# An expert stage in 56 full and 23 half tiles, its first tiles laid into the last retention slots, results stored by partition, tile and choice

**Trace summary.** How to read it: one execution, slowest core, us unless ns; L and a number is a source line. 1 busy time by engine, 2 the same in 40 slices (tenths; PEclk the granted TensorE clock), 3 DMA queues, 4 the chain that set the end, 5 groups by cost and what they waited for, 6 DMA issues and landing times.

```text
span 648.4 us, 24494 instructions
## 1 busy us (share of the span) xinstructions
PE 540.0 (83%) x8812; PEld 469.8 (72%) x8812; DVE 433.9 (67%) x1312; ACT 332.5 (51%) x897; POOL 330.8 (51%) x367
## 2 busy tenths in 40 slices
PE   4877988799999999988599999999999999996000
PEld 3766766677777777776489999999999999996000
DVE  6856679799999999999324454455554554553576
ACT  5743655566666666666245545545545445444121
POOL 6630051577777777750026656665666656655000
PEclk9985699899999999998789999999999999999555
DMA  8600013772222222223037777777777777771897
GB/s 231 225 10 17 11 52 104 221 206 70 70 70 71 67 70 79 71 77 134 9 108 258 240 232 252 247 244 258 245 234 254 246 235 252 240 241 38 238 309 230
DMA packets 101730, 104.86 MB, mean 162 GB/s; under 512 B 13862, under 2 KB 87089, under 8 KB 101568
## 3 DMA queue, kind: packets, MB, share of 16 engines
q1 hardware_dynamic: 88672, 83.41, 41.1%
q0 software_dynamic: 8704, 17.06, 8.1%
q10 hardware_dynamic: 4320, 3.93, 1.9%
HBM read 34.16 MB, written 24.44 MB: 90 GB/s over the span
## 4 chain that ended last, share of the span: by engine, by line
PE 70%; ACT 8%; DVE 8%; issue 7%; DMA 4%; SPq 1%; POOL 1%; ACTq 0%; DVEq 0%; POOLq 0%
PE bank L1132 20%; PE bank L1141 20%; PE bank L998 6%; PE bank L1014 5%; ACT qz L494 4%; DMA work<-y_d 4%; PE bank L976 3%; PE bank L959 3%; PE bank L1033 3%; PE bank L985 3%; PE bank L1122 3%; ACT qk L488 2%; PE bank L932 1%; DVE bst L650 1%; PE bank L950 1%
## 5 line engine op out<-in xcount | busy, mean ns | idle before, releaser
L445 POOL DMA_INDIRECT y_d<-work,yi x144 | 140.4, 975 | 150.9 <-DVE work L864 118.4
L425 POOL DMA_INDIRECT xs_d<-work,posu x128 | 123.5, 965 | 56.7 <-issue 38.7
L1132 PE MATMUL bank<-work 128*128 128x256 f32 x576 | 139.3, 385 | 2.8 <-ACT work L612 2.4
L1141 PE MATMUL bank<-work 128*128 128x128 f32 x1152 | 140.9, 276 | 0.5 <-DVE work L858 0.5
L1141 PEld LDWEIGHTS bank<-work 128*128 128x128 f32 x1152 | 134.9, 192 | 0.8 <-DVE work L858 0.7
L858 DVE TENSOR_TENSOR work<-bank,work 128x256 f32<-128x256 f32 x72 | 30.6, 425 | 132.3 <-PE bank L1141 132.3
L1132 PEld LDWEIGHTS bank<-work 128*128 128x128 f32 x576 | 105.6, 193 | 15.2 <-issue 2.6
L612 ACT ACTIVATE work<-bank,work 128x256 f32<-128x256 f32 x288 | 112.8, 481 | 0.4 <-PE bank L1132 0.4
L605 ACT ACTIVATE work<-bank 128x256 f32<-128x256 f32 x72 | 27.7, 384 | 138.2 <-PE bank L1122 138.2
L494 ACT ACTIVATE qz<-bank,tab 128x256 f32<-128x256 f32 x128 | 50.2, 475 | 73.0 <-PE bank L985 73.0
L740 DVE TENSOR_TENSOR xall<-bank,tab 128x512 f32<-128x512 f32 x128 | 78.9, 676 | 0.0
(11 more groups left out here) (139 smaller groups left out, 793.2 us busy)
## 6 DMA issues: line engine op xcount, KB each, us to landing
work<-stagef SPq DMA_DIRECT2D x72, 578.0 KB, 3.5
work<-xs_d SPq DMA_DIRECT2D x72, 132.0 KB, 3.1
xall<-in_x SPq DMA_DIRECT2D x32, 256.0 KB, 3.6
work<-y_d SPq DMA_DIRECT2D x32, 256.0 KB, 4.2
out<-work SPq DMA_DIRECT2D x16, 256.0 KB, 3.3
xin<-s_all ACTq DMA_DIRECT2D x30, 128.0 KB, 2.0
y_d<-work,yi POOLq DMA_INDIRECT x144, 2.9
tab<-tables SPq DMA_DIRECT2D x1, 2242.0 KB, 10.4
```

Of the source, the lines that this page charges most:

```text
L425: eng.indirect_dma_start(xs_d, bass.IndirectOffsetOnAxis(ap=posu[:, t, k:k + 1], axis=0), xn[:, t, :], None).then_inc(sem(f"rows_sent{j % ...
L445: eng.indirect_dma_start(y_d, bass.IndirectOffsetOnAxis(ap=yi[:, b, s:s + 1], axis=0), yb[:, b, s, :], None, bounds_check=TOPK * TOK - 1, ...
L1132: mm(BS[c][:, par * ET:(par + 1) * ET], wb[:, b, c * P:(c + 1) * P], xT[:, par], start=True, stop=True).then_inc(sem("layer1"), 1)
L1141: ins = mm(bank[:, s * DM:(s + 1) * DM], hT[:, par, c, s * P:(s + 1) * P], wb[:, b, W1W + c * DM:W1W + (c + 1) * DM], start=(c == 0), stop ...
```

**Starting point.**

| what | value |
|---|---|
| median of 3 runs | 651.41 us (650.55 to 653.56) |
| profiled execution, its own time | 650.7 us |
| its span in the trace | 648.4 us |
| TensorE matmul busy | 540.0 us (83%) |
| VectorE busy | 433.9 us (67%) |
| ScalarE busy | 332.5 us (51%) |
| GpSimd busy | 330.8 us (51%) |
| chain that ended last | TensorE 70%, ScalarE 8%, VectorE 8%, issue 7%, DMA 4% |
| results scattered (144 indirect DMAs), busy, mean | 140.4 us, 975 ns |

**Reference program.**

```python
xn = layernorm(x)                                    # per token
# s: retention with 16 heads of 8, decay mask, group norm, then WO
Q, K = rotate(xn @ WQ), rotate(xn @ WK); V = xn @ WV
s = group_norm(((Q @ K.T) * D) @ V, gamma, beta) @ WO
# mixture of 8 experts (128 -> 512 -> 128), top 2 of each token
top_w, sel = top_k(xn @ gate_w.T + gate_b, 2)
rw = softmax(top_w)
h = gelu(xn @ w1[e] + b1[e]); y = h @ w2[e] + b2[e]  # for the two chosen e
g = silu(sum of rw * y over the two)
out = x + s * g
```

**Patch.** There are three parts. The 72 tiles of 256 rows become 56 full tiles of 256 rows, as many as each expert fills, and 23 half tiles of 128 rows that take what is left over; a half tile loads its expert's whole weights. The transposes of tiles 0 and 1 and their layer 1 stand inside the last two retention slots, in other PSUM banks than the shared one, and ScalarE's copies and VectorE's row data of these tiles move with them. And a token's two results lie side by side in DRAM, ordered by partition, tile and choice, so that the last stage reads 4 KB per partition with one DMA where two DMAs read rows of 512 bytes. Beside this only the half tiles' rows are set to zero ahead of the scatter, no longer by places worked out at run time, and each row carries both choices' numbers (133 words instead of 132).

The diff, cut to its core:

```diff
-NET = -(-((TOK * TOPK + NE * (ET - 1)) // ET) // EB) * EB
-ROW = DM + 4
+NFULL = (TOK * TOPK - NE * (ET - 1)) // ET // EB * EB
+NHALF = (TOK * TOPK + NE * (P - 1)) // P - ES * NFULL
+NET = NFULL + NHALF
+NF4 = NFULL // EB
+ROW = DM + 5
 W1W, W2W = FF + FC, FF + DM
-    tok = np.arange(NT)[None, :] * P + part[:, None]
-    c["dest"] = tok - TOPK * TOK
-    c["gidx"] = np.broadcast_to(np.arange(NET), (P, NET))
-    c["dump"] = np.broadcast_to(NET + np.arange(NZ), (P, NZ))
+    c["dest"] = TOPK * (part[:, None] * NT + np.arange(NT)[None, :]) - TOPK * TOK
+    c["gidx"] = np.broadcast_to(np.concatenate([np.arange(NFULL), np.arange(NHALF)]), (P, NET))
...
             eng.wait_ge(sem("zeros_ready"), 1)
-            eng.wait_ge(sem("zero_tiles"), 1)
-            with eng.Fori(0, NZ) as j:
-                g = eng.value_load(zt[0:1, ds(j, 1)], min_val=0, max_val=NET + NZ - 1)
-                eng.dma_start(xs_d[ds(g * ET, ET), :].rearrange("(s p) d -> p s d", p=P), zero[:]).then_inc(sem("xs_zeroed"), 16)
+            for h in range(0, NHALF, ES):
+                rows = min(ES, NHALF - h)
+                eng.dma_start(xs_d[NFULL * ET + h * P:NFULL * ET + (h + rows) * P, :].rearrange("(s p) d -> p s d", p=P), zero[:, 0:rows]).then_inc(sem("xs_zeroed"), 16)
...
-            def tile_loads(i, b):
+            def tile_loads(i, b, s=ES):
                 g = EB * i + b
+                at = g * ET if s == ES else NFULL * ET + (g - NFULL) * P
                 if due(g - EB + 1):
                     eng.wait_ge(sem("rows_turned"), g - EB + 1)
-                    eng.wait_ge(sem("meta_kept"), g - EB + 1)
-                eng.dma_start(xr[:, b], xs_d[ds(g * ET, ET), :].rearrange("(s p) d -> p s d", p=P)).then_inc(sem(f"rows_read{b}"), 16)
+                    eng.wait_ge(sem("dest_row_kept"), g - EB + 1)
+                    eng.wait_ge(sem("weights_paired"), g - EB + 1)
+                eng.dma_start(xr[:, b, 0:s], xs_d[ds(at, s * P), :].rearrange("(s p) d -> p s d", p=P)).then_inc(sem(f"rows_read{b}"), 16)
                 e = eng.value_load(tmap[0:1, ds(g, 1)], min_val=0, max_val=NE - 1)
                 if due(g - EB + 1):
                     eng.wait_ge(sem("hidden"), FC * (g - EB + 1))
                     eng.wait_ge(sem("biased"), g - EB + 1)
                 eng.dma_start(wb[:, b], stage[:, ds(e, 1), :].rearrange("p o w -> p (o w)")).then_inc(sem(f"expert_weights{b}"), 16)
...
             eng.wait_ge(sem("s_kept"), NPAIR)
-            with eng.Fori(1, NLN + 1) as i:
+            with eng.Fori(1, NF4 - 1) as i:
                 for b in range(EB):
                     tile_loads(i, b)
-                eng.dma_start(by_tile_of(xall)[:, ds((i - 1) * LG, LG), :], by_tile(x)[:, ds((i - 1) * LG, LG), :]).then_inc(sem("x_again"), 16)
-            for i in range(NLN + 1, NET // EB):
-                for b in range(EB):
-                    tile_loads(i, b)
-
-
+                x_again((i - 1) * XT, XT)
             for b in range(EB):
-                for s in range(ES):
-                    eng.wait_ge(sem(f"results_sent{b}{s}"), 16 * NET // EB)
+                tile_loads(NF4 - 1, b)
+            x_again((NF4 - 2) * XT, NT - (NF4 - 2) * XT)
+            for g in range(NFULL, NET):
+                tile_loads(g // EB, g % EB, 1)
+
+
+            for b in range(EB):
+                eng.wait_ge(sem(f"results_sent{b}1"), 16 * NF4)
+                eng.wait_ge(sem(f"results_sent{b}0"), 16 * len(range(b, NET, EB)))
...
-                for k in range(TOPK):
-                    eng.dma_start(ly[:, b, k], by_tile(y_d)[:, ds(n * LG + k * NT, LG), :]).then_inc(sem(f"results_in{b}"), 16)
+                eng.dma_start(ly[:, b], y_d.rearrange("(p t k) d -> p t k d", p=P, k=TOPK)[:, ds(n * LG, LG)]).then_inc(sem(f"results_in{b}"), 16)
...
             eng.wait_ge(sem("totals_kept"), 1)
-            step(eng.tensor_scalar(tiles[:], tot[:], 1.0 / ET, (ET - 1.0) / ET - 0.5 + 0.5 / ET, ALU.mult, ALU.add))
-            step(eng.tensor_scalar(tiles[:], tiles[:], MAGIC, None, ALU.add))
...
+            whole(full, tot, ET, 0.0)
+            sum_below(full_before, full)
+            step(eng.tensor_tensor(full_upto[:], full_before[:], full[:], ALU.add))
+            step(eng.tensor_scalar(full_upto[:], full_upto[:], float(NFULL), None, ALU.min))
+            step(eng.tensor_scalar(full_before[:], full_before[:], float(NFULL), None, ALU.min))
+            step(eng.tensor_tensor(taken[:], full_upto[:], full_before[:], ALU.subtract))
+            step(eng.tensor_scalar(full_end[:], taken[:], float(ET), None, ALU.mult))
+            step(eng.tensor_tensor(rest[:], tot[:], full_end[:], ALU.subtract))
+            whole(half, rest, P, P - 1.0)
+            sum_below(half_before, half)
+            step(eng.tensor_tensor(half_upto[:], half_before[:], half[:], ALU.add))
+            step(eng.tensor_scalar(full_row[:], full_before[:], float(ET), None, ALU.mult))
+            step(eng.tensor_scalar(shift_row[:], half_before[:], float(P), float(NFULL * ET), ALU.mult, ALU.add))
+            step(eng.tensor_tensor(shift_row[:], shift_row[:], full_end[:], ALU.subtract))
+            step(eng.tensor_tensor(shift_row[:], shift_row[:], full_row[:], ALU.subtract))
...
             eng.wait_ge(sem("rank_kept"), 1)
-            step(eng.tensor_tensor(rank[:], rank[:], first[:].rearrange("p (o e) -> p o e", o=1).broadcast_to([P, NT, NE]), ALU.add))
+            every = lambda a: a[:].rearrange("p (o e) -> p o e", o=1).broadcast_to([P, NT, NE])
+            step(eng.tensor_tensor(ra[:], rank[:], every(full_end), ALU.subtract))
+            step(eng.tensor_scalar(ra[:], ra[:], 0.0, None, ALU.is_ge))
+            step(eng.tensor_tensor(ra[:], ra[:], every(shift_row), ALU.mult))
+            step(eng.tensor_tensor(rank[:], rank[:], every(full_row), ALU.add))
+            step(eng.tensor_tensor(rank[:], rank[:], ra[:], ALU.add))
...
-            def give(g, b):
+            def give(g, b, count=ES):
 
                 eng.wait_ge(sem("weighted"), g + 1)
                 eng.sem_inc(sem("weighted_seen"), 1)
-                for s in range(ES):
+                for s in range(count):
                     eng.indirect_dma_start(y_d, bass.IndirectOffsetOnAxis(ap=yi[:, b, s:s + 1], axis=0),
                                            yb[:, b, s, :], None, bounds_check=TOPK * TOK - 1,
                                            oob_is_err=False).then_inc(sem(f"results_sent{b}{s}"), 16)
...
+            turns(eng, NF4, body)
+            for g in range(NFULL, NET):
+                give(g, g % EB, 1)
+                if g % EB == EB - 1 and g // EB < NLN:
+                    add_beta(g // EB)
...
+            for q in range(2):
+                slot(NPAIR // QPS - 1, q)
+            turn_in(0, 0, bank=BB)
+            turn_in(1, 1, bank=BA)
+            slot(NPAIR // QPS - 1, 2)
+            root(NPAIR - 1)
+            gelu(0, 0, 0)
+            s_out(NPAIR - 1)
...
+            def take_meta(i, off, s=ES):
                 g, b = EB * i + off, off % EB
                 eng.wait_ge(sem(f"rows_read{b}"), 16 * (i + off // EB + 1))
                 if due(g - EB + 1):
                     eng.wait_ge(sem("weighted"), g - EB + 1)
-                eng.tensor_copy(mt[:, b], xr[:, b, :, DM:ROW]).then_inc(sem("meta_kept"), 1)
-
-            def finish(i, b):
+                eng.tensor_scalar(chosen[:, b, 0:s], xr[:, b, 0:s, DM + 1:DM + 3], tmr[:, ds(g, 1)], None, ALU.is_equal).then_inc(sem("choice_marked"), 1)
+                eng.wait_ge(sem("choice_marked"), g + 1)
+                eng.scalar_tensor_tensor(dest_row[:, b, 0:s], chosen[:, b, 0:s, 1], 1.0, xr[:, b, 0:s, DM], ALU.mult, ALU.add).then_inc(sem("dest_row_kept"), 1)
+                eng.tensor_tensor(wpair[:, b, 0:s], chosen[:, b, 0:s], xr[:, b, 0:s, DM + 3:ROW], ALU.mult).then_inc(sem("weights_paired"), 1)
...
             eng.wait_ge(sem("tile_experts"), 2)
             take_meta(0, 0)
             take_meta(0, 1)
-            def body(i, more=EB):
+            slot(NPAIR // QPS - 1, 3)
...
             with eng.Fori(2, NPAIR // 2 - 2) as i:
                 body(i)
             body(NPAIR // 2 - 2)
-            body(NPAIR // 2 - 1)
-            eng.wait_ge(sem("s_kept"), NPAIR)
-
-
-            def turn_rows(i, off):
+
+
+            def turn_rows(i, off, count=ES, bank=BST):
                 g, b = EB * i + off, off % EB
                 eng.wait_ge(sem(f"rows_read{b}"), 16 * (i + off // EB + 1))
-                if due(g):
+                if bank is BST and due(g):
                     eng.wait_ge(sem("rows_T_kept"), g)
-                for s in range(ES):
-                    ins = eng.transpose(BST[:, s * P:(s + 1) * P], xr[:, b, s, 0:DM], ident)
+                for s in range(count):
+                    ins = eng.transpose(bank[:, s * P:(s + 1) * P], xr[:, b, s, 0:DM], ident)
                 ins.then_inc(sem("rows_turned"), 1)
 
-            def layer1(i, off):
+            def layer1(i, off, rows=ET):
```

(159 more changed lines are left out.)

47 lines of the change are left out of this document (19 added, 28 removed).

**After the run.** The edit saved 2.9% of the run time.

The changed kernel takes 632.33 us, median of 4 runs (631.62 to 635.37), beside 651.98 us of the kernel before (median of 4): 19.65 us less, a ratio of 0.9707 with a 95% interval of 0.9667 to 0.9747. Its profiled execution took 632.4 us, of which the trace spans 630.6. One run of the kernel before, taken beside the last two experiments, took 744.2 us at a mean granted clock of 0.72 and is left out of every comparison.

What follows compares the result with a forecast made beforehand. TensorE in the expert stage, then the DMA engines after it, were taken to set the end; 651.4 - 8 (expert start) - 7 (half tiles) - 2.5 (result reads) = 634 us, 8 times in 10 between 624 and 643.

Steps and rivals of the forecast that it cites:

- the 8 us forecast for the start of the expert stage: Between retention and experts: first two tiles' transposes and layer 1 fill TensorE's waits, first layer 2 some 8 us earlier.
- the 7 us of the half tiles: Expert stage: 56 full tiles at 209 us plus 23 half tiles at 53 make 262 against 269, 7 us gained.
- the 2.5 us of the last stage: Last stage: 8.4 MB of results read in 4 KB runs at 336 instead of 306 GB/s, 2.5 us less.
- 2.3 us a half tile: Expert stage: time taken per half tile with latency included, 23 x 2.3 = 53 us.
- Half of a full tile's 3.74 us of TensorE: Expert stage: a half tile would need 1.87 us of TensorE.
- the DMA engines' rate: Half tiles: loading 725 kB each, including all the expert's weights, wants about 2.2 us, above TensorE's 1.87.
- the 2.2 us that the prediction worked out for the DMA engines: Half tiles: time for the DMA engines to move one half tile's 725 kB, before latency.
- a rate worked out for the weights' copy inside SBUF, 336 GB/s: Rate estimated from the expert stage's weight loads, applied to the last stage's long reads in place of 306 GB/s.
- The scatter of rows: Before the expert stage: GpSimd's longer slot arithmetic delays it by perhaps 5 us, which idle time should just absorb.
- The forecast for the slower side: Results 64 KB apart slow scattered writes and last reads, half tiles wait for weights: about 659 us; slower, chance 0.03.

Runs made afterwards that it cites:

- the last two experiments: Changed kernel with each half tile's weight load cut to a quarter, 626.31 us; the same with its expert number a constant as well, 624.88 us.

**Why the time came out as predicted, and which steps did not.**

The time was forecast at 634 us (624 to 643) and measured at 632.3. The direction and the total held, but of the terms of the sum one was too small, one too large, and the third came about in another way. In the traces the 8 us forecast for the start of the expert stage became 9.7, the 7 us of the half tiles 4.1 and the 2.5 us of the last stage 2.2, and 1.8 us more lie in an earlier end of retention that is not shown to come from the change. That the errors cancel in the sum is luck.

The main cause of the gain is the junction of retention and experts. From the end of the last variance product, TensorE's share in retention's last group norm, to VectorE's bias add on the first layer 2 result the kernel before took 17.7 us and the changed one 6.6. With that part alone undone the stretch was 17.8 us again and the kernel took 641.9 us, 9.6 more than the changed kernel's 632.3. In the changed kernel 1.4 us are lost again right behind it: the second bias add comes 5.1 us after the first, not 3.7, since the third tile's transpose stands right before its layer 1. So the junction is worth 9.7 us net. The prediction had this mechanism, the first two tiles' transposes and layer 1 put into TensorE's waits, and said 8 us. What it undersized is the clock: it read the granted clock of 0.61 to 0.71, but its 8 us have no term for it. In the kernel before TensorE waits 2.81 us for the last pair's reciprocal and 2.35 us for ScalarE's first gelu, ahead of which ScalarE loads a table for 1.28 us, and the two layer 1 then take 3.78 and 3.05 us; in the changed kernel the second takes 1.97 us and the first 1.89. With the first tiles again after the retention slots, but TensorE given useless products in its waits, the stretch was 13.5 us and the kernel took 637.5: 4.3 us of the gain are the clock, and 5.5 net the order. The Trainium skill, "TensorE: Matmul & The Clock Gate", section "What's actually happening", says that the default state is throttled and that activity releases it; the traces agree, since the clock was 1.00 with the products and 0.50 to 0.85 without them, in the same order of work.

The tile term was oversized: 23 half tiles in place of 16 full ones were to save 7 us, and saved 4.1. The stretch from the first to the last bias add, VectorE's first step on each layer 2 result, shortened by 2.7 us (263.7 to 261.0), with the 1.4 us lost after the junction in it; with the junction undone alone it was 259.3, 4.4 less than before. The prediction took 2.3 us a half tile; measured are 2.42, as 53.3 us lie between the first and last half tile's bias add, 22 intervals. Two things in it were off. Half of a full tile's 3.74 us of TensorE is 1.87, but a half tile takes it 2.00: layer 1 of 128 columns takes 0.99 us, more than half of the 1.73 us for 256. And it named the DMA engines' rate as what sets the pace, where the trace shows SyncE first. The chain of work that ended last in the changed kernel, over one half tile of SyncE:

```profile
542.14 0.50 SPq L301
...
542.74 0.53 SPq L296
543.27 0.04 issue
543.31 0.85 SPq L297
544.19 0.15 SPq L297
...
544.61 0.50 SPq L301
545.11 0.04 issue
```

These are one tile's issue of the weights' load, then for the next the issue of the rows' load, the read of the expert's number from SBUF into a register, register arithmetic, and the issue of the weights' load: 2.47 us a tile from issue to issue (542.14, 544.61), with no wait in it. A full tile of 3.74 us hides this; a half tile doesn't. With the number a constant the half tiles took 49.3 us in place of 53.3 and the kernel 630.2; with a quarter of the weights' bytes 47.9 us and 626.3; with both 44.0 us and 624.9, TensorE's own rate. Without the read it is 2.24 us a tile, close to the 2.2 us that the prediction worked out for the DMA engines, so what it left out is the read. Both limit the tiles, and they are coupled, because the read takes 850 ns beside whole weight loads and 436 ns beside a quarter of them. The Trainium skill, "DMA: Bandwidth & Descriptors", section "Latency and other measured facts", gives a floor of about 600 ns for such a load; here the shortest took 268 ns, and the measurement decides.

The last stage was to gain 2.5 us by reading results in runs of 4 KB instead of 512 bytes. The part from the last bias add to the end did shorten by 2.2 us, but not by that: from the first issue of a result read to the end it is 48.1 us before and 47.4 after, and 47.4 with the old order of results put back, where the kernel took 633.7 us. Over the six kernels traced with long runs it is 46.2 to 48.1, so a gain of under about 1 us is not excluded. The step that failed is that a rate worked out for the weights' copy inside SBUF, 336 GB/s, would set this stage's time once its rows are long. In a window of mid stage the DMA share was 0.92 with long runs, 1.05 before and 1.03 with the old order put back, and yet the stage doesn't end sooner. What limits it instead was not isolated; VectorE, busy 7.0 of 10 us there, waits for reads of 5.4 us while SyncE holds each new read behind a store. Most of the 2.2 us (1.5) came from the last tile: it is a half one, with one scatter instead of two, so the first read is issued 3.8 us after the last bias add instead of 5.3.

The scatter of rows was forecast to be some 5 us later because of GpSimd's longer arithmetic. Its first DMA was issued at 105.7 us instead of 118.6, as GpSimd no longer waits 18.0 us for the rows set to zero at places worked out at run time. The 18.0 us less the 12.9 by which it comes earlier leave about 5 us of longer arithmetic, an estimate, as forecast; the wait that went was not in the forecast. That all this brought no time is argued, not isolated: the first tile's rows are turned at 305.8 us, while the scatter's last issue was at 279.8 us even before. The remaining 1.8 us, by which retention ends earlier, are not shown to come from the change: in the kernels that have the same work up to there the last variance product ends between 311.0 and 313.6 us, and before the change it ended at 313.6.

The forecast for the slower side, that results 64 KB apart slow the scattered writes, did not come: the median from issue to landing of the result scatter is 2.9 us before, 2.4 after, and 2.5 with the old order put back.

**What to carry to other kernels.**

Where one stage drains and the next fills, price the junction from the last product of the one to the second result of the other, with TensorE's slower products in it; the first tiles of the next stage placed in those waits win back the wait and the clock. Before cutting tiles in half, add up what each queue does per tile regardless of its size: here SyncE's two issues and one register read, 2.47 us, and the whole expert's weights were hidden under a tile of 3.74 us, and kept a tile of 2.00 us from running at its rate. A total that comes out right can hide terms that don't: read each stretch between two landmarks in both traces.

**What the runs showed of the hardware that was not expected.**

SyncE's read of one word from SBUF into a register took 0.27 to 1.00 us. In the half tiles its median was 850 ns beside whole weight loads (272 GB/s) and 436 ns with a quarter of the weights' bytes (120 to 141 GB/s). It doesn't follow the rate alone: in the full tiles it was 899 ns beside 254 GB/s.

VectorE's multiply of two SBUF operands, 0.29 us for a half tile, took 1.60 us when GpSimd's sum of 128x512 ran over it. The timeline, in the kernel whose half tiles take the expert's number as a constant:

```profile
544.69 0.29 DVE L908 TENSOR_TENSOR work<-work,weight 128x128 f32<-128x128 f32 x1
...
546.69 1.60 DVE L908 TENSOR_TENSOR work<-work,weight 128x128 f32<-128x128 f32 x1
...
546.84 1.29 POOL L473 TENSOR_TENSOR s_all<-s_all,bwo 128x512 f32<-128x512 f32 x1
```

The Trainium skill, "SBUF — State Buffer", section "Who interferes with whom", says that a VectorE instruction with two SBUF inputs contends with a GpSimd instruction that reads SBUF; this row agrees. With the number constant and a quarter of the weights' bytes, and the same sums on GpSimd, the half tiles still averaged 2.00 us, so here it costs nothing by itself.
